# A mixer with routed experts on one NeuronCore: f's first half in a PSUM bank of its own, ranks a step later, and another order on all engines

## The chip, the cores and the metric

The kernel runs on one NeuronCore of a Trainium2 chip. The metric is device time in microseconds, lower is better. The engines are TensorE (PE), VectorE (DVE), ScalarE (ACT), GpSimd (POOL) and SyncE (SP); each runs its own instructions in order and waits on semaphores for the others.

## The reference, cut to what matters

```python
mod = (_silu(L0_c) @ L0_wmod).reshape(16, 6, 1, -1)
sa, ca, ga, sb, cb, gb = (mod[:, q] for q in range(6))
ga = (2 * (ga >= 0) - 1) * jnp.maximum(jnp.abs(ga), 0.25)       # gb likewise
h = _layernorm(x) * (1 + ca) + sa                               # x: [16, 512, 256]
i_raw, f_raw, g_raw = h @ Wi, h @ Wf, h @ Wg
i_raw, f_raw = causal conv of 4 taps, each channel by itself
forget = sigmoid(f_raw);  i = silu(i_raw) * (1 - forget)
h_t = forget_t * h_(t-1) + i_t                                  # scan over t
o = h_t * rsqrt(mean(h_t**2) + eps) * g_norm_weight * silu(g_raw)
x = x + ga * (o @ Wo)
h = _layernorm(x) * (1 + cb) + sb
logits = (layernorm(h) * gamma + beta) @ gate.T                 # 8 experts, the top 2 are used
y = sum over the two experts of  prob * (gelu(h @ w1[e].T) @ w2[e].T)
out = x + gb * y
```

## The kernel before

The work is one sequence of 512 tokens at a time (B = 16 sequences, T = 512, C = 256; M = 2 halves of the channels, J = 4 blocks of 128 tokens). Products in float16 are split in a high and a low part, three matmuls for each.

**The mixer** is a software pipeline over steps t = -1 to 17. In step t the engines work on five sequences at once: n = t+2 (statistics and normalising of x), a = t+1 (transposes, i and f projections, four taps, the first half of the scan), b = t (g projection, second half of the scan, product u, output projection, gate, residual, statistics), c = t-1 (normalised h2, its transposes, router scores, picks), d = t-2 (probabilities, ranks, scatter). The order on each engine is written out by hand, once per engine, in a function `step(t, s)`; `steps` unrolls the first and last steps and puts the others, two at a time, in a loop. The last three steps have own branches, `final(b)`, `final(c)`, `final(d)`.

What the change and the prediction touch:

- PE: transposes of xn (L1148), g and i projections (L1123 to L1125 with WPH, WPL), sums of squares (L1166), output projection into banks 4 and 5 (`opj`, L1175 to L1177), f's first half (L1123 to L1125 with WFH, WFL) into bank 4, transposes of h2 (L1190), f's second half into bank 5, router scores (L1202), rank counts (L1213, L1216). f waits for `attn_ok`, because it is written where VectorE still reads the output projection.
- DVE: u's products (L829, L832), probabilities (L839 to L850), ranks (L856 to L868), variance (L873), scale of h2 (L881), `attend` (L916, output projection times rms and gate), taps (L924), the correction of the first columns (`edge`, L937), statistics (L792, L796), the scan (L803, L806), logits (L974), picks (L979 to L996).
- POOL: the powers -1/2 (rms L632; L589 and L591 for three variances), the shift of h2 (L637), the residual X + attn (L646), eight scatters of h2's rows to `sorted_x` (L599, indirect DMA, 128 rows each), and the low part of the staged expert weights, WEL (L662).
- SP, in each step, after it has waited for the WEL subtraction: the next staged weights (L521), gate rows (L524), scale and shift rows (L531), the store of X (L546), the gain rows, which go into the last 256 columns of each row of h2 (L538), then x three steps ahead (L514). The first scatter waits for the gain rows of its sequence.

```python
                    if has(a):

                        stage_lo.wait(sp, b)
...
                        if not final(c):
                            scattered.wait(sp, c - 2)
                            gain_rows(h2[1 - s], c)
```

After the last scatter, rows that no token fills are written: padding behind each expert's tokens, and two spare blocks of 256 rows with their zeros in the output (SP, L562 to L569). **The experts** follow behind a barrier: 71 blocks of 256 rows, each read from `sorted_x`, transposed, multiplied, and added to the output by an indirect DMA (L1290).

Of the kernel before, what the change touches and what calls it, by code (L numbers as in the profile page):

```python
# [18 lines left out]
ALU = mybir.AluOpType  # L19
# [22 lines left out]
HW = TAPS + T  # L42
ARENA = 16000
# [21 lines left out]
def build(nc, x, wi, wf, wg, conv_i, conv_f, conv_f_rows, gnorm, wo, gamma, beta, gate, w12, c_t, wmod, out):  # L65
    with ExitStack() as ctx:
# [32 lines left out]
        minus_half = sb("minus_half", [P, J])  # L99
# [60 lines left out]
        KEPT_AT = ARENA - (J * C + J * 8 + 3 * J)  # L160
        assert at[0] <= KEPT_AT
        at = [KEPT_AT]
        xn = place(at, [J, C])
# [23 lines left out]
        pad_ok = sem("pad_ok")  # L187
        setup_dve = sem("setup_dve")

        with nc.Block() as block:  # L190
# [21 lines left out]
            def _(pool):  # L212
# [11 lines left out]
                               allow_small_or_imprecise_dtypes=True).then_inc(consts, 1)  # L224
                pool.wait_ge(consts, 8)
# [8 lines left out]
                nc.gpsimd.tensor_tensor(r1, v1, minus_half[:], ALU.pow).then_inc(rstd1.sem, 1)  # L234
                pool.wait_ge(consts, 10)

# [155 lines left out]
        h2 = [place(at, [J, ROW]) for _ in range(2)]  # L392
        bns2, bns3 = (place(at, [J, 6]) for _ in range(2))
        mv2, mv3 = (place(at, [J, 2]) for _ in range(2))
        r2, r3, rms = (place(at, [J]) for _ in range(3))
        v2, v3, v4 = (place(at, [J]) for _ in range(3))
# [12 lines left out]
        other_tag = place(at, [SUB, 2])  # L409
# [3 lines left out]
        forget = opj  # L413
        ssq = bank[6][:, 0:J]
# [4 lines left out]
        SOON, LATE = 2, 5  # L419
# [24 lines left out]
        zeroed, free_ok = sem("zeroed"), sem("free_ok")  # L444
        last_scaled, last_shifted = sem("last_scaled"), sem("last_shifted")
# [10 lines left out]
        EDGE = M * (TAPS - 2) + 2  # L456
# [14 lines left out]
        scored, var3, rstd3 = count("scored", 1), count("var3", 1), count("rstd3", 1)  # L471
# [9 lines left out]
        scattered = count("scattered", 16 * 2 * J)  # L481
# [12 lines left out]
        def has(n):  # L494

            return not isinstance(n, int) or 0 <= n < B

# [8 lines left out]
        with nc.Block() as block:  # L506

            @block.sync
            def _(sp):
                def step(t, s):  # L510
# [24 lines left out]
                    def gain_rows(rows, k):  # L535

                        gain_in.wait(sp, k - 1)
                        sp.dma_start(rows[:, :, GAIN:ROW],  # L538
                                     mod_rows[bass.ds(k, 1), 3 * C:4 * C].unsqueeze(1).to_broadcast([P, J, C])
                                     ).then_inc(gain_in.sem, 16)  # L540

                    if has(b) and not final(b):
                        scale_rows()
                    if has(c):
# [14 lines left out]
                steps(sp, step, ahead=4, behind=2)  # L559
# [4 lines left out]
                spare = sorted_x[E * REGION + BLK:E * REGION + 2 * BLK, :].rearrange("(s p) c -> p s c", p=P)  # L564
                sp.dma_start(spare[:, :, 0:TOKEN], padding[:, :, 0:TOKEN]).then_inc(padded, 16)
                sp.dma_start(spare[:, :, TOKEN:PICK + 1], other_tag).then_inc(padded, 16)
                sp.dma_start(spare[:, :, P1:ROW], padding[:, :, P1:ROW]).then_inc(padded, 16)
                for n in range(2):
                    sp.dma_start(out[N + n * BLK:N + (n + 1) * BLK, :].rearrange("(s p) c -> p s c", p=P),  # L569
                                 padding[:, :, 0:C]).then_inc(stored, 16)  # L570
# [5 lines left out]
                sp.wait_ge(padded, 16 * (E + 4))  # L576
                sp.wait_ge(stored, 16 * (B + 2))

            @block.gpsimd
            def _(pool):  # L580
# [4 lines left out]
                def rstd(n, moments, mv, v, var, r, ok):  # L585

                    moments.wait(pool, n)
                    settle()
                    nc.gpsimd.tensor_scalar(v, mv[:, :, 1], EPS, None, ALU.add).then_inc(var.sem, 1)  # L589
                    var.wait(pool, n)  # L590
                    nc.gpsimd.tensor_tensor(r, v, minus_half[:], ALU.pow).then_inc(ok.sem, 1)  # L591

                def step(t, s):
                    n, a, b, c, d = t + 2, t + 1, t, t - 1, t - 2

                    def scatter(buffer, pieces):

                        for i in pieces:
                            pool.indirect_dma_start(sorted_x, bass.IndirectOffsetOnAxis(ap=slots_b[s][:, i:i + 1], axis=0),  # L599
                                                    buffer[:, i % J], None).then_inc(scattered.sem, 16)  # L600

                    def scatter_begin(buffer, pieces):
# [4 lines left out]
                        gain_in.wait(pool, d)  # L607
# [3 lines left out]
                    if final(b):  # L611

                        rms_in.wait(pool, b)
                        nc.gpsimd.tensor_tensor(rms, v4, minus_half[:], ALU.pow).then_inc(rms_ok.sem, 1)
                        scatter_begin(h2[s], range(0, 2))
                        rstd(c, moments3, mv3, v3, var3, r3, rstd3)
                        scatter(h2[s], range(2, 4))
                        rstd(b, moments2, mv2, v2, var2, r2, rstd2)
                        scatter(h2[s], range(4, 2 * J))
                        return  # L620
                    if final(c):

                        scatter_begin(h2[s], range(0, 3))
                        rstd(c, moments3, mv3, v3, var3, r3, rstd3)
# [851 lines left out]
```

## Time and profile before

| | us |
|---|---|
| three runs, median (lowest to highest) | 1024.58 (1020.32 to 1025.73) |
| profiled execution, its own time | 1023.93 |
| its span, first to last instruction | 1021.9 |
| from the mixer's first transposes to the first scatter of step 2 | 32.9 to 119.2 |
| first scatter of step 2 to first scatter of step 15 | 119.2 to 539.1 |
| to the experts' first transposes | 539.1 to 598.9 |
| experts | 598.9 to 1021.9 |

The span is 2.0 us shorter than the execution's own time. An engine's busy time is the time in its instructions; a wait is the idle time ahead of an instruction, with the instruction or DMA that ended it. The granted clock of TensorE is given as a share of 2.4 GHz, so 0.50 is 1.2 GHz.

### The profile page before, as it was taken

The numbers are of one execution on the slowest core, as the hardware profiler recorded it, in microseconds if no ns is written. First come the engines' busy times: TensorE is split into PE (matmuls) and PEld (weight loads), VectorE is DVE, ScalarE is ACT, GpSimd is POOL, SyncE is SP. The second block draws the span as 40 slices with busy tenths as digits, with TensorE's granted clock in tenths as the row PEclk, the third lists the DMA queues.
The fourth block names the chain that finished last, engine by engine and source line by source line (L and its number), as shares of the span: only waits on it lengthen the run. The fifth ranks groups of instructions, "written<-read, shape, count | busy, mean of one in ns | idle before, by whom it ended". The sixth has DMA issues, their size and how long they took to land. (4 is left out here: it accounts for less than half of the span.)

```text
span 1021.9 us, 24340 instructions
## 1 busy us (share of the span) xinstructions
PE 848.3 (83%) x6272; PEld 628.5 (62%) x6273; DVE 724.9 (71%) x2271; ACT 398.0 (39%) x705; POOL 554.8 (54%) x441
## 2 busy tenths in 40 slices
PE   4698878878787879788782159999999999999995
PEld 3355545444444545454452148989898889899894
DVE  3678877877788777878877436776767667677773
ACT  3256556444654556354541012323232223233331
POOL 1034455865567555866664605565656555656565
PEclk9699998999899979999986569999999999999998
DMA  4201454344534444344448746677776776777674
GB/s 145 91 4 54 126 164 145 114 144 149 139 131 141 142 149 148 114 149 129 140 157 222 270 155 136 134 140 139 130 148 127 137 143 133 143 139 143 127 141 67
DMA packets 108461, 139.21 MB, mean 136 GB/s; under 512 B 10240, under 2 KB 93440, under 8 KB 108432
## 3 DMA queue, kind: packets, MB, share of 16 engines
q1 hardware_dynamic: 57344, 65.41, 23.8%
q0 software_dynamic: 30688, 52.45, 23.6%
q10 hardware_dynamic: 20400, 21.02, 7.3%
q8 instruction: 11, 0.18, 0.1%
q14 instruction: 18, 0.15, 0.1%
HBM read 72.15 MB, written 66.69 MB: 136 GB/s over the span
## 5 line engine op out<-in xcount | busy, mean ns | idle before, releaser
L1290 POOL DMA_INDIRECT out_x<-arena x142 | 232.2, 1635 | 199.9 <-DVE arena L1360 97.1
L599 POOL DMA_INDIRECT sorted_x<-arena x128 | 129.1, 1009 | 56.9 <-issue 41.7
L1432 PE MATMUL bank<-WEH,arena 128*128 x568 | 154.9, 273 | 3.4 <-DVE arena L1374 3.4
L1416 PE MATMUL bank<-arena,WEH 128*128 128x256 f16 x568 | 155.7, 274 | 0.1
L1417 PE MATMUL bank<-arena,WEH 128*128 128x256 f16 x568 | 155.6, 274 | 0.0
L1418 PE MATMUL bank<-arena,WEL 128*128 128x256 f16 x568 | 155.6, 274 | 0.0
L1433 PE MATMUL bank<-WEL,arena 128*128 x568 | 154.8, 273 | 0.0
L1434 PE MATMUL bank<-WEH,arena 128*128 x568 | 154.8, 273 | 0.0
L1330 ACT ACTIVATE arena<-bank 128x512 f32<-128x512 f32 x142 | 80.0, 595 | 147.2 <-PE bank L1418 92.2
L1123 PE MATMUL bank<-arena,WFH 128*128 128x512 f16 x256 | 101.0, 395 | 37.1 <-DVE arena L916 37.1
L632 POOL TENSOR_TENSOR arena<-arena,minus_half 128x4 f32<-128x4 f32 x15 | 28.9, 1927 | 147.4 <-DVE arena L873 147.4
L1320 ACT ACTIVATE arena<-bank 128x512 f16<-128x512 f32 x71 | 42.4, 597 | 164.1 <-PE bank L1403 164.1
L1124 PE MATMUL bank<-arena,WFH 128*128 128x512 f16 x256 | 99.9, 390 | 0.0
L1125 PE MATMUL bank<-arena,WFL 128*128 128x512 f16 x256 | 99.9, 390 | 0.0
L1374 DVE SCALAR_TENSOR_TENSOR arena<-arena 128x512 f16<-128x512 f32 x142 | 91.0, 680 | 0.0
L1370 DVE TENSOR_SCALAR arena<-arena 128x512 f16<-128x512 f32 x142 | 62.4, 473 | 21.5 <-ACT arena L1330 19.6
L736 ACT ACTIVATE arena<-bank 128x512 f32<-128x512 f32 x32 | 17.5, 594 | 150.3 <-PE bank L1190 150.3
L1360 DVE CAST arena<-arena 128x2 int32<-128x2 f32 x71 | 14.1, 198 | 85.4 <-DMA out_x<-arena 85.1
L1384 DVE SCALAR_TENSOR_TENSOR arena<-bank,arena 128x256 f32<-128x256 f32 x142 | 62.2, 479 | 11.9 <-PE bank L1434 4.2
L1123 PEld LDWEIGHTS bank<-arena,WFH 128*128 128x128 f16 x256 | 26.7, 104 | 68.5 <-DVE arena L916 41.0
L924 DVE SCALAR_TENSOR_TENSOR arena<-bank,conv_s,arena 128x511 f32<-128x511 f32 (+2 forms) x96 | 65.6, 739 | 3.6 <-ACT arena L724 3.6
L1403 PE MATMUL bank<-ident,arena 128*128 128x128 f32 x284 | 43.6, 277 | 27.3 <-DMA arena<-sorted_x 27.3
(196 smaller groups left out, 1967.7 us busy)
## 6 DMA issues: line engine op xcount, KB each, us to landing
arena<-sorted_x ACTq DMA_DIRECT2D x71, 260.0 KB
arena<-sorted_x SPq DMA_DIRECT2D x71, 256.0 KB
X<-in_x SPq DMA_DIRECT2D x16, 512.0 KB, 10.5
arena<-in_w SPq DMA_DIRECT2D x16, 512.0 KB, 3.3
out_x<-X SPq DMA_DIRECT2D x16, 512.0 KB, 5.5
arena<-mod_rows SPq DMA_DIRECT2D x16, 512.0 KB, 9.9
arena<-mod_rows SPq DMA_DIRECT2D x16, 256.0 KB, 4.6
sorted_x<-arena SPq DMA_DIRECT2D x5, 516.0 KB, 11.1
```

Of the source, the lines that this page charges most:

```text
L599: pool.indirect_dma_start(sorted_x, bass.IndirectOffsetOnAxis(ap=slots_b[s][:, i:i + 1], axis=0), buffer[:, i % J], None).then_inc(scatter ...
L1123: nc.tensor.matmul(dst, wh, hh[r][:, k, first:first + T], start=i == 0, stop=False)
L1124: nc.tensor.matmul(dst, wh, hl[r][:, k, first:first + T], start=False, stop=False)
L1125: last = nc.tensor.matmul(dst, wl, hh[r][:, k, first:first + T], start=False, stop=i == len(ways) - 1)
L1290: pool.indirect_dma_start(out, bass.IndirectOffsetOnAxis(ap=index[s][:, t:t + 1], axis=0), yo[s][:, t], None, compute_op=ALU.add).then_inc ...
L1374: nc.vector.scalar_tensor_tensor(flat(gl[s][:, 2 * n:2 * n + 2]), flat(gel[s][:, 2 * n:2 * n + 2]), S, flat(gh[s][:, 2 * n:2 * n + 2]), AL ...
L1416: nc.tensor.matmul(dst, WEH[:, cols], xh[s][:, m], start=m == 0, stop=False)
L1417: nc.tensor.matmul(dst, WEH[:, cols], xl[s][:, m], start=False, stop=False)
L1418: last = nc.tensor.matmul(dst, WEL[:, cols], xh[s][:, m], start=False, stop=m == M - 1)
L1432: nc.tensor.matmul(dst, gh[r][:, f, tok], WEH[:, cols], start=f == 0, stop=False)
L1433: nc.tensor.matmul(dst, gh[r][:, f, tok], WEL[:, cols], start=False, stop=False)
L1434: last = nc.tensor.matmul(dst, gl[r][:, f, tok], WEH[:, cols], start=False, stop=f == FC - 1)
```

## The change

- f's first half is written to bank 6, which was used only for the four sums of squares; these move to free columns of bank 7. It waits only for the scan of the sequence before. The second half's first three products now stand ahead of the transposes of h2, and three more behind them.
- The rank counts of a sequence are made in the next step, between the i projection and the sums of squares.
- On POOL the power for x's variance and one scatter stand ahead of the shift of h2 and the residual; the variances of x1 and h2 are raised to -1/2 by one instruction of eight columns; two scatters stand behind WEL.
- DVE: the correction of the first columns stands ahead of the taps, the last tap of the second half between the two parts of the scan; the statistics of x ahead of the ranks; scaling of h2 behind `attend`; logits apart from the picks.
- ACT: it writes the low pad too; the probabilities' tanh is a step later; h2's normalising stands behind u's high half; the first tanh and silu of the scan stand ahead of the copies of h2's transposes.
- The spare rows are zeroed and sent at the mixer's start, from the place of the second h2 buffer, which is first filled in step 2. Scatters count on one semaphore for each of the two buffers. In the last step SP issues the scale rows first and the last gain rows on a semaphore of their own.

```diff
         opj = bank[4:6]
-        forget = opj
-        ssq = bank[6][:, 0:J]
+        forget = [bank[6], opj[0]]
+        ssq = bank[7][:, 192:192 + J]
...
-        SOON, LATE = 2, 5
+        SOON, LATE = 3, 6
```

SP:

```diff
-                    if has(b) and not final(b):
+                    if has(b):
                         scale_rows()
...
                         if not final(c):
-                            scattered.wait(sp, c - 2)
-                            gain_rows(h2[1 - s], c)
+                            wait_scattered(sp, c - 2, 1 - s)
+                            gain_in.wait(sp, c - 1)
+                            if isinstance(c, int) and c == 1:
+                                sp.wait_ge(spare_out, 16 * 6)
+                            gain_rows(h2[1 - s], c, gain_in.sem)
...
-                        gain_rows(h2_last, b)
-                        scale_rows()
+                        gain_rows(h2_last, b, last_gain)
...
+                sp.dma_start(empty[0], spare_rows).then_inc(spare_out, 16)
...
                 steps(sp, step, ahead=4, behind=2)
-                sp.wait_ge(padding_ok, 2 + 2 * SUB)
-
-                sp.dma_start(sorted_x[E * REGION:E * REGION + BLK, :].rearrange("(s p) c -> p s c", p=P),
-                             padding).then_inc(padded, 16)
...
+                sp.wait_ge(padding_ok, 1 + SUB)
```

PE:

```diff
                     if has(a):
-                        attn_ok.wait(pe, b, J // 2)
+                        scanned.wait(pe, b, 1)
                         project_f(0, 1 - s, 0, M * TAPS)
+                        attn_ok.wait(pe, b, J // 2)
+                        project_f(1, 1 - s, 0, LEAD)
...
                     if has(a):
-                        attn_ok.wait(pe, b)
-                        project_f(1, 1 - s, 0, LEAD)
+                        project_f(1, 1 - s, LEAD, LATER)
```

POOL:

```diff
+                def rstd2_of(n, both):
+
+                    rows = slice(0, 2 * J if both else J)
+                    moments2.wait(pool, n)
+                    if both:
+                        moments3.wait(pool, n - 1)
+                    settle()
+                    nc.gpsimd.tensor_scalar(v23[:, rows], mv23[:, rows, 1], EPS, None, ALU.add).then_inc(var2.sem, 1)
+                    var2.wait(pool, n)
+                    nc.gpsimd.tensor_tensor(r23[:, rows], v23[:, rows], minus_half[:, rows], ALU.pow).then_inc(rstd2.sem, 1)
```

**GpSimd, the last step of the pipeline that has all parts (t = 14).** L632 and L638 are the power for rms, L637 and L688 the shift of h2, L599 and L646 the scatters, L646 and L695 the residual, L662 and L707 WEL. Before:

```order
L632 TENSOR_TENSOR arena<-arena,minus_half 128x4 [waits rms_in]
L637 TENSOR_TENSOR arena<-arena 128x4x256 [waits cs_in,scaled2]
L599 DMA sorted_x<-arena 68096x516 [waits gain_in,prob_ok,slot_ok,tagged]
L599 DMA sorted_x<-arena 68096x516
L646 TENSOR_TENSOR X<-X,arena 128x1024 [waits attn_ok]
L599 DMA sorted_x<-arena 68096x516 x3
L589 TENSOR_SCALAR arena<-arena 128x4 [waits moments3]
L591 TENSOR_TENSOR arena<-arena,minus_half 128x4 [waits var3]
L589 TENSOR_SCALAR arena<-arena 128x4 [waits moments2]
```

The second power, three more scatters and L662 follow. Now:

```order
L638 TENSOR_TENSOR arena<-arena,minus_half 128x4 [waits rms_in]
L646 DMA sorted_x<-arena 68096x516 [waits gain_in,prob_ok,slot_ok,tagged]
L688 TENSOR_TENSOR arena<-arena 128x4x256 [waits cs_in,scaled2]
L695 TENSOR_TENSOR X<-X,arena 128x1024 [waits attn_ok]
L646 DMA sorted_x<-arena 68096x516 x2
L622 TENSOR_SCALAR arena<-arena 128x8 [waits moments2,moments3]
L624 TENSOR_TENSOR arena<-arena,minus_half 128x8 [waits var2]
L646 DMA sorted_x<-arena 68096x516 x3
L707 TENSOR_TENSOR WEL<-arena,WEH 128x1024 [waits stage_scaled]
L646 DMA sorted_x<-arena 68096x516 x2
```

The shift of h2 has moved behind the first scatter, which waits for `gain_in`; two scatters have moved behind WEL. In the steps that have a sequence n, its power stood behind the residual (L646) and now stands ahead of the first scatter.

**TensorE, the same step, around the transposes of h2** (L1190, now L1259). L1123 to L1125 and L1179 to L1181 are f's products. Before:

```order
L1124 MATMUL bank<-arena,WFH 128x512
L1125 MATMUL bank<-arena,WFL 128x512
L1190 MATMUL bank<-ident,arena 128x128 [waits h2_ok,h_lo]
L1190 MATMUL bank<-ident,arena 128x128 x7
L1123 MATMUL bank<-arena,WFH 128x512 [waits attn_ok]
```

Now:

```order
L1179 MATMUL bank<-arena,WFH 128x512 [waits attn_ok]
L1180 MATMUL bank<-arena,WFH 128x512
L1181 MATMUL bank<-arena,WFL 128x512
L1179 MATMUL bank<-arena,WFH 128x512
L1180 MATMUL bank<-arena,WFH 128x512
L1181 MATMUL bank<-arena,WFL 128x512
L1179 MATMUL bank<-arena,WFH 128x512
L1180 MATMUL bank<-arena,WFH 128x512
L1181 MATMUL bank<-arena,WFL 128x512
L1259 MATMUL bank<-ident,arena 128x128 [waits h2_ok,h_lo]
```

The nine products of f's second half that wait for `attend` have moved ahead of the transposes.

## Rows read from the trace of the kernel before

**Rows 1.** The page: span, and the line of the engines' busy time.

```profile
span 1021.9 us, 24340 instructions
PE 848.3 (83%) x6272; PEld 628.5 (62%) x6273; DVE 724.9 (71%) x2271; ACT 398.0 (39%) x705; POOL 554.8 (54%) x441
```

**Rows 2.** By stretch: PE, PEld, DVE, ACT, POOL busy; clock, DMA share, GB/s.

```profile
32.90:119.20 86.30, 77.03 (x426) 43.33 (x427) 60.59 (x168) 48.52 (x85) 25.93 (x21) 0.93 0.24 72
119.20:539.10 419.90, 342.71 (x2035) 204.34 (x2033) 330.20 (x1124) 213.91 (x383) 265.54 (x231) 0.91 0.45 140
539.10:598.90 59.80, 8.57 (x68) 7.82 (x69) 28.95 (x138) 5.09 (x10) 28.09 (x30) 0.54 0.75 239
598.90:1021.90 423.00, 407.63 (x3692) 365.07 (x3692) 288.23 (x781) 122.31 (x213) 232.24 (x142) 0.98 0.70 132
```

**Rows 3.** Timeline of POOL: first scatter of step 2 and of step 15.

```profile
119.21 1.23 POOL L599 DMA_INDIRECT sorted_x<-arena  x1 [0.37 <-issue]
...
539.14 1.04 POOL L599 DMA_INDIRECT sorted_x<-arena  x1 [3.15 <-DMA arena<-mod_rows]
```

**Rows 4.** Timeline of PE: start, duration, and in brackets the wait before.

```profile
313.20 0.39 PE L1123 MATMUL bank<-arena,WFH 128*128 128x512 f16 x1 [2.96 <-DVE arena L916]
...
330.64 0.18 PE L1213 MATMUL bank<-arena,before 128*128 128x8 f16 x1 [4.31 <-DVE arena L996]
...
331.03 1.95 PE L1148 MATMUL bank<-ident,arena 128*128 128x128 f32 x8
```

**Rows 5.** Timeline of POOL, from one first scatter to the next.

```profile
315.87 1.04 POOL L599 DMA_INDIRECT sorted_x<-arena  x1 [1.52 <-DMA arena<-mod_rows]
...
320.86 1.05 POOL L591 TENSOR_TENSOR arena<-arena,minus_half 128x4 f32<-128x4 f32 x1
...
323.50 0.97 POOL L599 DMA_INDIRECT sorted_x<-arena  x1 [0.31 <-issue]
...
325.77 0.25 POOL L589 TENSOR_SCALAR arena<-arena 128x4 f32<-128x4 f32 x1
...
332.32 2.14 POOL L662 TENSOR_TENSOR WEL<-arena,WEH 128x1024 f32 x1
...
345.76 2.34 POOL L637 TENSOR_TENSOR arena<-arena 128x1024 f32<-128x1024 f32 x1
348.46 1.04 POOL L599 DMA_INDIRECT sorted_x<-arena  x1 [0.36 <-issue]
```

**Rows 6.** Timeline of SP's queue: issues in step 2 and in the same interval.

```profile
104.18 0.50 SPq L538 DMA_DIRECT2D arena<-mod_rows  x1
...
334.73 0.35 SPq L521 DMA_DIRECT2D arena<-in_w  x1
...
337.62 0.39 SPq L538 DMA_DIRECT2D arena<-mod_rows  x1
```

**Rows 7.** The line of the gain rows (L538).

```profile
DMA to landing us min/median/max: 8.0/9.9/11.0
```

**Rows 8.** The software queue on the page; two stretches around the gain rows.

```profile
q0 software_dynamic: 30688, 52.45, 23.6%
...
302.70:305.20 2.50, 2.50 (x13) 0.99 (x11) 2.47 (x4) 2.50 (x6) 0.00 (x0) 1.00 0.58 200
305.20:315.90 10.70, 7.71 (x55) 5.37 (x54) 8.24 (x30) 4.61 (x7) 4.43 (x3) 1.00 0.79 186
```

**Rows 9.** Timeline of DVE: five taps of one step.

```profile
315.63 3.38 DVE L924 SCALAR_TENSOR_TENSOR arena<-bank,conv_s,arena 128x511 f32<-128x511 f32 x5
```

**Rows 10.** Timelines of POOL, DVE, PE in the last steps.

```profile
564.56 0.97 POOL L599 DMA_INDIRECT sorted_x<-arena  x1 [9.66 <-issue]
568.31 0.62 DVE L974 SCALAR_TENSOR_TENSOR arena<-bank,arena,gate_b 128x8 f32<-128x8 f32 x4 [6.31 <-POOL arena L591]
573.72 0.15 DVE L1086 CAST arena<-base 1x8 int32<-1x8 f32 x1
598.90 1.12 PE L1403 MATMUL bank<-ident,arena 128*128 128x128 f32 x4 [27.02 <-DMA arena<-sorted_x]
```

More of the change, by code:

```diff
@@ L42 @@
 HW = TAPS + T
+SPARE_AT = 12064
 ARENA = 16000
@@ L480, in build @@
         tagged = count("tagged", 3)
-        scattered = count("scattered", 16 * 2 * J)
+        scattered = [sem(f"scattered{p}") for p in range(2)]
         def steps(eng, step, ahead=2, behind=1):
@@ L663, in step @@
                                                 ALU.subtract).then_inc(stage_lo.sem, 1)
+                    if has(d):
+                        scatter(h2[s], range(LATE, 2 * J))
                 steps(pool, step)
-                scattered.wait(pool, B - 1)
+                for n in (B - 2, B - 1):
+                    wait_scattered(pool, n, n % 2)
             @block.scalar
@@ L717, in step @@
                             nc.scalar.activation(uh[:, m], sg[:, m], ACT.Copy, scale=S).then_inc(u_hi.sem, 1)
+                    if has(c) and not final(c):
+                        off2_ok.wait(act, c)
+                        rstd2.wait(act, c)
+                        wait_scattered(act, c - 2, 1 - s)
+                        if isinstance(c, int) and c == 1:
+                            act.wait_ge(spare_out, 16 * 6)
+                        for j in range(J):
+                            normalise(j)
                     if has(a):
@@ L1159, in step @@
                             project(0, m, 1 - s)
+                    if has(d):
+                        hot2_ok.wait(pe, d)
+                        score_in.wait(pe, d)
+                        for j in range(J):
+                            for i in range(j + 1):
+                                nc.tensor.matmul(ahead[:, j * E:(j + 1) * E], (before if i == j else ones16)[:],
+                                                 hot2[:, i], start=i == 0, stop=i == j)
+                        for j in range(J):
+                            last = nc.tensor.matmul(total, ones16[:], hot2[:, j], start=j == 0, stop=j == J - 1)
+                        last.then_inc(counted.sem, 1)
                     if has(b):
@@ L1205, in step @@
                     if has(a):
-                        project_f(1, 1 - s, LEAD, M * TAPS)
-                    if has(c):
-                        hot2_ok.wait(pe, c)
-                        score_in.wait(pe, c)
-                        for j in range(J):
-                            for i in range(j + 1):
-                                nc.tensor.matmul(ahead[:, j * E:(j + 1) * E], (before if i == j else ones16)[:],
-                                                 hot2[:, i], start=i == 0, stop=i == j)
-                        for j in range(J):
-                            last = nc.tensor.matmul(total, ones16[:], hot2[:, j], start=j == 0, stop=j == J - 1)
-                        last.then_inc(counted.sem, 1)
+                        project_f(1, 1 - s, LATER, M * TAPS)
                 steps(pe, step)
```

298 lines of the change are left out of this document (162 added, 136 removed).

## The prediction

> **What bounds the kernel now.** I read the page first [rows 1]: no engine is near its limit over the whole span. The table by stretch [rows 2] says where that holds. The expert stage (598.9 to 1021.9 us) is TensorE's, 407.6 of 423.0 us busy, and the change leaves its code alone. The mixer is different. Between the first scatter of step 2 (119.21) and that of step 15 (539.14) lie 13 intervals of 32.3 us [rows 2, 3]. TensorE is busy 342.7 us of them (26.4 an interval), VectorE 330.2 (25.4), GpSimd 265.5 (20.4), ScalarE 213.9 (16.5). So about 6 us of each interval belong to no engine: a chain of waits that closes on itself from step to step. Then come 59.8 us in which TensorE works 8.6 [rows 2].
>
> The obvious waits are TensorE's [rows 4]: 2.96 us before f's first half, for VectorE to empty the output banks (L916), and 4.31 us before the rank counts, for VectorE's picks (L996); after it the transposes run 1.95 us at the lower level of the clock. The change aims at both. But I ask what closes the ring, and I find it on the queues. Take one interval of GpSimd [rows 5]: first scatter at 315.87, the WEL subtraction from 332.32 to 334.46. SP had waited for that: it issues the next staged weights at 334.73 and, behind gate rows, scale rows and the store of X, the gain rows at 337.62 [rows 6]. The next step's first scatter waits for these (the gain is part of the row scattered) and starts at 348.46, 10.84 later; they take 8.0 to 11.0 us to land, median 9.9 [rows 7]. So 18.59 + 3.16 + 10.84 = 32.59, the whole interval: **a ring scatter, WEL, SP, gain rows, scatter**. In the interval shown the add on h2 (L637) started at 345.76 and ended only just before [rows 5], so compute and the ring are close.
>
> **The change, part by part, on that ring.** GpSimd's share of 18.59 us: the power for the next x (L589, L591) moves ahead of the first scatter: 0.25 + 0.08 + 1.05 and 0.2 of turnaround, -1.58 [rows 5]. Inside the ring stood all eight scatters (2, 3, 3); now six (1, 2, 3), the last two stand behind WEL: 2 x 1.27 = -2.54 (0.97 and a gap of 0.30, [rows 5]). The shift add on h2 (L637) moves in behind the first scatter, so it now waits for the gain rows too: +2.34 [rows 5]. The two variance powers become one of eight columns. No row has eight columns: one of four takes 1.05, a cheap four-column operation 0.25 [rows 5], so eight cost between 1.05 and 2.1. I take 1.85 (0.8 for each four columns on top of 0.25), since a power costs so much more than an add: -0.55; bounds -1.35 and -0.3. Sum: 18.59 becomes 16.26, **-2.33**.
>
> SP's 3.16: same order of issues, one semaphore for two; 0.
>
> The landing: two scatters now go out together with the SP's burst. The software queue took 23.6% of the span for 52.45 MB [rows 8], 4.6 us a MB, so two scatters of 0.264 MB are 2.4 us of all engines. In the 2.5 us before the gain rows' issue the engines are 58% busy, in the 10.7 after it 79% [rows 8]: 3.3 us are free, but in pieces. Bounds 0 and +2.4; I take **+0.8**, nearer the free end. The Trainium skill ("DMA: Bandwidth & Descriptors", Queues, rings and completion order) has each DMA engine take turns packet by packet between its queues. By that the burst would give way for all of the 2.4 us and the sum below would end at 1014; this is a rival. No run here shows it yet.
>
> An interval thus loses 1.53 us, 13 of them **20 us**.
>
> What is off the ring: f's first half in bank 6 removes the 2.96, ranks a step later the 4.31 [rows 4]; with the ring standing these are not gained but turn up as a wait of TensorE for h2 (its transposes now hang on the add behind the gain rows). The edge correction ahead of the taps, the low pad on ScalarE, the pair-probability tanh a step later and h2's normalising behind u's high half only change places on engines with idle time (ScalarE is 51% busy, [rows 2]): 0; with that cover gone, 0.2 us each for the pads, and for the normalising its own four operations in front of the scaling.
>
> Would compute allow 30.8 us? Its own new ring goes from h2 ready over VectorE's statistics, picks, next step's products, attend and scaling back to the add: 25.4 of work less the taps that fall outside (3.38 for five, [rows 9]) and edges, 21.9; plus the add 2.34; plus waits I put at 0.8 (u's high half), 1.1 (output projection) and 2.6 (scores, on a TensorE that has just waited): 28.7. Below 30.8, so the DMA ring stays the later one, by 2 us.
>
> Start: in step 1 to 2 the gain rows went out at 104.18 [rows 6] and the scatter came 15.0 later (119.21), 4.2 more than in the ring: there compute was last, and there the two TensorE waits count: **-4** (0 to -6). The six spare-row transfers (1.54 MB) now stand on SP ahead of x for step 2, of staged weights and gate rows of step 0. The DMA is 24% busy in that stretch [rows 2], and these are wanted only some 20 us later. 0; with no cover 1.54 MB at 132 to 239 GB/s is 6 to 12 us, once. GpSimd's new memsets fall in its idle time before the first statistics.
>
> End: from 539.1 the last two steps hang on GpSimd, which stands 9.66 us before a scatter [rows 10], in a stretch with the DMA 75% busy [rows 2] and the spare rows just queued. VectorE waits 6.31 us there for the power [rows 10], the final ranks come at 573.7, experts' first transposes at 598.9. Without the spare rows, and with the scale rows of the last step issued early, I let the stall go except what takes its place: one more scatter ahead of the power, 1.27, and scores at the low clock, some 1.4. **-7** (0 to -9).
>
> Sum: 1023.93 (this execution; the median of the runs shown is 0.65 higher) - 20 - 4 - 7 = **993 us**. Unknowns at their ends: best 13 x 3.13 + 6 + 9 = 56 less, 968; worst -2.08 + 2.4 an interval, nothing at the ends, 1028.
>
> **Rivals.**
> - The gain rows stop being last, and compute sets 28.7 us: needs landing at the short end (8.0, [rows 7]) or earlier issue. 13 x 3.6 + 11 = 58 less, 966. For it: a spread of 3 us in landing. Against: the burst ahead of them is unchanged.
> - The two scatters push the burst by their whole 2.4 us: interval -2.33 + 2.4, nothing gained on the ring; 11 from start and end, some 1014. The same if TensorE's wait only moves to h2 and compute rises to 32.3.
> - **Slower.** The h2 add now waits for the gain rows, and behind it the X add, TensorE's transposes, both statistics. If the burst beside scatters lands 4 us later (13.9 to 15 us instead of 9.9 to 11), the interval is +1.7, 13 x 1.7 - 11 = +11, 1035. It decides at 3.2 us: below it start and end pay, above it the kernel is slower. Against: total bytes per interval are the same, DMA 45% busy [rows 2].
>
> **Numbers.** Forecast (985 to 1008) 0.55; compute ring 0.18; scatters in the way 0.19; slower 0.08. A difference of 0.5% (5 us) is about what a measurement of this kernel can tell from none. Faster by more than that is the first two and most of the third, 0.85; within it 0.08; slower 0.07. The range from 966 to 1017 takes in the compute ring and most of the third case, and leaves out some 0.16.
>
> **What would show it.** The interval between first scatters at 30.8 us (29 to 31.7), with the first scatter waiting for the gain rows in nearly every step and GpSimd idle before it; scatter to end of WEL 16.3; issue of gain rows to scatter 11 to 12; the eight-column power near 1.85. TensorE: no wait before f's first half and the ranks, 2 to 4 us before the h2 transposes. The 9.66 us stall gone. Wrong if the first scatter no longer waits for the DMA, or if issue to scatter is above 13 us.

## The result, and the profile after

The changed kernel takes 1012.2 us (median of four runs, 1009.2 to 1013.4) against 1025.2 for the one before on the same chip: ratio 0.9876, 95% interval 0.9839 to 0.9913. It is faster, by 13 us where 31 were forecast, and the interval does not reach 1. The profiled execution took 1012.4 us, its span is 1009.7.

The table by stretch, cut at the same events as [rows 2] (columns: stretch, its length, then the busy time of PE, weight load, DVE, ACT and POOL, the granted clock, the DMA share, GB/s):

```profile
core 0: us, PE busy (x) PEld busy (x) DVE busy (x) ACT busy (x) POOL busy (x), PEclk, DMA share, GB/s
31.90:112.50 80.60, 75.16 (x432) 43.51 (x433) 61.49 (x168) 49.12 (x89) 22.58 (x20) 0.95 0.34 97
112.50:494.60 382.10, 320.05 (x1916) 192.53 (x1914) 303.77 (x1024) 200.69 (x366) 230.08 (x191) 0.92 0.48 142
494.60:535.40 40.80, 22.58 (x122) 14.69 (x120) 29.04 (x86) 18.26 (x30) 19.34 (x17) 0.73 0.44 119
535.40:591.20 55.80, 8.88 (x63) 8.12 (x63) 27.42 (x132) 4.90 (x9) 26.05 (x28) 0.50 0.64 224
591.20:1009.70 418.50, 405.89 (x3692) 364.85 (x3692) 289.04 (x781) 125.04 (x213) 227.94 (x142) 0.99 0.70 134
```

Against the kernel before: the mixer starts 1.0 us sooner; the start goes from 86.3 to 80.6; the twelve intervals between the first scatters of steps 2 and 14 from 390.4 to 382.1; **the thirteenth from 29.5 to 40.8**; the end from 59.8 to 55.8; the experts, whose code is the same, from 423.0 to 418.5. The last is not put down to the change: that stretch took 418.5 to 424.1 us in eight profiles of this study, with no order in them, and the changed kernel's is the shortest. Without it the change gains 7.7 us of span, not 12.2.

GpSimd in the interval that answers to [rows 5] (columns: start, duration, engine, line, operation; in brackets the idle time before it and what ended it):

```profile
305.03 1.08 POOL L646 DMA_INDIRECT sorted_x<-arena  x1 [6.38 <-DMA arena<-mod_rows]
306.14 2.36 POOL L688 TENSOR_TENSOR arena<-arena 128x1024 f32<-128x1024 f32 x1
...
313.62 1.67 POOL L624 TENSOR_TENSOR arena<-arena,minus_half 128x8 f32<-128x8 f32 x1
...
319.12 2.14 POOL L707 TENSOR_TENSOR WEL<-arena,WEH 128x1024 f32 x1
321.43 0.99 POOL L646 DMA_INDIRECT sorted_x<-arena  x1 [0.17 <-issue]
322.72 1.02 POOL L646 DMA_INDIRECT sorted_x<-arena  x1 [0.31 <-issue]
...
336.84 1.08 POOL L646 DMA_INDIRECT sorted_x<-arena  x1 [6.93 <-DMA arena<-mod_rows]
```

SP in it, which answers to [rows 6]; the last row is the gain rows:

```profile
321.64 0.35 SPq L543 DMA_DIRECT2D arena<-in_w  x1
...
324.40 0.39 SPq L559 DMA_DIRECT2D arena<-mod_rows  x1
```

First scatter to the end of WEL 16.23 us (before 18.59), to the gain rows' issue 3.14, to the next first scatter 12.44: the ring of the forecast stands. Over the eleven steps in the middle the three parts have a mean of 16.30 + 2.71 + 12.76 = 31.77 us, and before 18.59 + 2.71 + 11.30 = 32.60. The first scatter waits for the gain rows with GpSimd idle 9 times, 65.7 us in sum; in the kernel before it did 8 times, but only 13.2 us in sum, so there the engines were hardly sooner than the landing. They land in 11.5 us (median of nine) where [rows 7] have 9.9:

```profile
issues: line engine op xcount, KB each, median us to landing
arena<-in_w SPq DMA_DIRECT2D x10, 512.0 KB, 3.9
out_x<-X SPq DMA_DIRECT2D x9, 512.0 KB, 6.8
arena<-mod_rows SPq DMA_DIRECT2D x9, 512.0 KB, 11.5
```

The waits between 112 and 535 us, with the sum, number and longest of each, show one that no part of the sum had:

```profile
engine line waited for: us in total, times, longest us
ACT arena L729 <- DMA sorted_x<-arena: 87.6, 13, 12.3
POOL sorted_x L646 <- DMA arena<-mod_rows: 65.7, 9, 8.7
...
PE bank L1259 <- POOL arena L688: 43.5, 10, 6.5
...
DVE arena L926 <- ACT arena L729: 30.9, 9, 9.2
```

TensorE has no wait before f's first half or the ranks; as forecast it waits before the transposes of h2 (L1259, 43.5 us in ten, 4.4 each where 2 to 4 were forecast). But ScalarE, which normalises h2 into the buffer from which rows were scattered (L729), now waits for these scatters to land, since two of them leave after WEL, beside SP's burst. It stands up to 12.3 us, and VectorE's scaling (L926) and all behind it stand with it. ScalarE in the thirteenth interval:

```profile
526.77 2.07 ACT L729 ACTIVATE arena<-X,arena 128x256 f32<-128x256 f32 x4 [10.30 <-DMA sorted_x<-arena]
```

From the start of the last of the eight scatters to this normalising it is 6.2 to 8.2 us in ten of the thirteen steps, and 12.3, 12.4 and 10.4 in the first and the last two. VectorE in the last two steps that have this scaling as a whole:

```profile
496.02 1.23 DVE L926 TENSOR_TENSOR arena<-arena 128x1024 f32<-128x1024 f32 x1 [7.23 <-ACT arena L729]
528.88 1.23 DVE L926 TENSOR_TENSOR arena<-arena 128x1024 f32<-128x1024 f32 x1 [9.19 <-ACT arena L729]
```

And GpSimd's stall at the end, 9.66 us in [rows 10], is still there without the spare rows:

```profile
556.32 0.97 POOL L646 DMA_INDIRECT sorted_x<-arena  x1 [8.25 <-issue]
```

### The profile page after: what moved, and what is told of

Its sections match the earlier page's. It is cut to its first block and busy times, and to the rows that moved or that the text cites. A ratio compares the mean times of both kernels' runs of the same rounds, so it can differ in the third digit from the quotient of the medians.

```text
span 1009.7 us, 24352 instructions
## 1 busy us (share of the span) xinstructions
PE 845.1 (84%) x6272; PEld 631.4 (63%) x6273; DVE 727.7 (72%) x2252; ACT 406.1 (40%) x721; POOL 530.4 (53%) x418
## 5 line engine op out<-in xcount | busy, mean ns | idle before, releaser
L1349 POOL DMA_INDIRECT out_x<-arena x142 | 227.9, 1605 | 199.9 <-DMA out_x<-arena 82.1
L646 POOL DMA_INDIRECT sorted_x<-arena x128 | 130.1, 1016 | 113.5 <-DMA arena<-mod_rows 65.7
L1389 ACT ACTIVATE arena<-bank 128x512 f32<-128x512 f32 x142 | 82.8, 597 | 116.8 <-PE bank L1477 93.6
L1179 PE MATMUL bank<-arena,WFH 128*128 128x512 f16 x256 | 102.6, 401 | 0.0
L1180 PE MATMUL bank<-arena,WFH 128*128 128x512 f16 x256 | 102.3, 400 | 0.0
L1181 PE MATMUL bank<-arena,WFL 128*128 128x512 f16 x256 | 101.6, 397 | 0.0
L1179 PE MATMUL bank<-arena,WPH 128*128 128x512 f16 x128 | 52.9, 413 | 28.7 <-DVE arena L865 28.7
L1259 PE MATMUL bank<-ident,arena 128*128 128x128 f32 x128 | 25.4, 364 | 58.4 <-POOL arena L688 43.5
L729 ACT ACTIVATE arena<-X,arena 128x256 f32 (+1 forms) x64 | 33.2, 589 | 94.2 <-DMA sorted_x<-arena 87.6
L1462 PE MATMUL bank<-ident,arena 128*128 128x128 f32 x284 | 43.6, 277 | 27.2 <-DMA arena<-sorted_x 27.2
L638 POOL TENSOR_TENSOR arena<-arena,minus_half 128x4 f32<-128x4 f32 x16 | 16.6, 1034 | 84.9 <-DVE arena L918 84.9
```

Source lines behind the costliest of these rows:

```text
L1179: nc.tensor.matmul(dst, wh, hh[r][:, k, first:first + T], start=i == 0, stop=False)
L1180: nc.tensor.matmul(dst, wh, hl[r][:, k, first:first + T], start=False, stop=False)
L1181: last = nc.tensor.matmul(dst, wl, hh[r][:, k, first:first + T], start=False, stop=i == len(ways) - 1)
L1349: pool.indirect_dma_start(out, bass.IndirectOffsetOnAxis(ap=index[s][:, t:t + 1], axis=0), yo[s][:, t], None, compute_op=ALU.add).then_inc ...
```

## The experiments

**Theory A**: two rings over DMA landings close the interval, one over the gain rows, one over the scatters that free the h2 buffer; the change's savings on the engines count only once these are gone. **Theory B**: the engines' own chain, with f or VectorE in it, closes it. All kernels compute the whole result. Times are medians. The runs were made on four chips, and "before" was 1022 to 1026 us beside them, so differences of 1 to 3 us between two kernels of different chips are within what the chips differ by.

### Open the rings one at a time

SP issues the gain rows at the head of its step, ahead of the wait for WEL (e1):

```diff
+                    if has(c) and not final(c):
+                        wait_scattered(sp, c - 2, 1 - s)
+                        gain_in.wait(sp, c - 1)
+                        if isinstance(c, int) and c == 1:
+                            sp.wait_ge(spare_out, 16 * 6)
+                        gain_rows(h2[1 - s], c, gain_in.sem)
                     if has(t + 3):
                         x_in.wait(sp, n)
...
-                        if not final(c):
...
-                            gain_rows(h2[1 - s], c, gain_in.sem)
```

> The changed kernel, with the gain rows issued by SP at the head of its step, before it waits for the WEL subtraction (as soon as the scatters of two sequences before have landed). Theory A (two rings over DMA landings set the interval: the gain rows, and the two scatters behind WEL that hold the h2 buffer): the first scatter no longer waits for the gain rows, the interval falls from 31.8 to 29 to 30 us, 975 to 990 us in all. Theory B (compute sets the interval, the landings only show up as the last of several equal waits): no gain over 5 us, 1007 to 1015.

All scatters stand ahead of WEL (e2), and both edits together (e5):

```diff
-        SOON, LATE = 3, 6
+        SOON, LATE = 3, 8
```

> The changed kernel, with the last two scatters put back ahead of the WEL subtraction. Theory A: issue to landing of the gain rows falls back from 11.9 to about 10 us, but 2.5 us come back into the ring ahead of WEL, so intervals of 32 to 32.7 us (+6 to +10 in sum); ScalarE's wait for landed scatters before it normalises h2 falls below 2 us a step, and with it the interval of 40.8 us from step 14 to 15 falls to about 31 (-10). In all 1005 to 1018. Theory B: the same intervals as in the changed kernel, 1012.

> Both edits at once: gain rows at the head of SP's step, and all scatters ahead of WEL. Theory A: neither landing is on a ring any more, and the interval falls to that of compute, 28.5 to 29.5 us, with 31 from step 14 to 15: 960 to 978 us. Theory B: 1007 to 1015.

Measured: e1 **962.3** (ratio 0.9378, 0.9324 to 0.9433), e2 **1013.1** (0.9881, 0.9827 to 0.9935), e5 **951.0** (0.9282, 0.9229 to 0.9334). One issue moved up on SP is worth 50 us, nearly four times the change itself, and more than was expected; e1 and e5 lie below the ranges of both theories. The second ring is worth nothing while the first stands, 11 us behind it. The time of e2 can't tell theory A from B, but its intervals do, as A has them: the twelve take 387.4 us instead of 382.1, the thirteenth 31.7 instead of 40.8, and what that makes shorter is taken up by the end and by experts of 421.4 us for 418.5. e2 also prices the two scatters beside the burst: its parts are 18.77 + 2.71 + 10.79 us, so they put 12.76 - 10.79 = **1.97 us** on the gain rows' way. DMA issues of e2:

```profile
issues: line engine op xcount, KB each, median us to landing
arena<-in_w SPq DMA_DIRECT2D x9, 512.0 KB, 3.2
out_x<-X SPq DMA_DIRECT2D x9, 512.0 KB, 5.2
arena<-mod_rows SPq DMA_DIRECT2D x9, 512.0 KB, 9.9
```

Why is e1 worth so much? The first scatter of a step waits for gain rows that SP issued in the step before. In the changed kernel they leave there near the end, behind WEL; in e1 and e5 at the head, which comes right behind the last burst. SP's queue in e5, from the scale rows on (the stage and the gate rows stand ahead of them):

```profile
325.28 0.33 SPq L565 DMA_DIRECT2D arena<-mod_rows  x1
325.84 0.41 SPq L573 DMA_DIRECT2D out_x<-X  x1
327.03 0.38 SPq L536 DMA_DIRECT2D arena<-mod_rows  x1
327.91 0.71 SPq L548 DMA_DIRECT2D X<-in_x  x1
```

The gain rows (L536) still stand between the store and x and still take 11.0 us to land (median). What has changed is the deadline: from their issue to the scatter that needs them it is 32 to 33 us in the middle steps, and 12.76 in the changed kernel.

In e5 the interval is 27.6 us, 28.7 having been estimated for the engines' chain. Three intervals of it: VectorE works 26.2 of 27.8 us, TensorE 25.4.

```profile
304.00:331.70 27.70, 25.13 (x158) 15.33 (x156) 26.44 (x87) 16.90 (x31) 19.07 (x16) 0.94 0.49 167
331.70:359.30 27.60, 24.49 (x150) 15.44 (x149) 26.65 (x86) 17.01 (x31) 19.10 (x17) 0.88 0.54 167
359.30:387.30 28.00, 26.46 (x171) 16.08 (x170) 25.55 (x87) 16.79 (x31) 19.06 (x17) 1.00 0.62 167
sum 83.30, PE 76.08 PEld 46.84 DVE 78.64 ACT 50.69 POOL 57.23; mean PE 25.36 PEld 15.61 DVE 26.21 ACT 16.90 POOL 19.08
```

### The thirteenth interval

Only in the unrolled step t = 14 do the last two scatters stand ahead of WEL (e7):

```diff
+                    late = 2 * J if isinstance(d, int) and d >= B - 5 else LATE
                     if has(d):
-                        scatter(h2[s], range(SOON, LATE))
+                        scatter(h2[s], range(SOON, late))
```

> The changed kernel, but in the one unrolled step that writes out sequence 12 (the last step with scatters behind WEL) the last two scatters stand ahead of WEL. Theory A (the 11.3 us that the interval from step 14 to step 15 grew by come from ScalarE's normalising, which waits for the landing of those two scatters, 10 to 12 us late beside SyncE's burst): that interval falls from 40.8 us to 31 to 34, the first expert's read comes 5 to 9 us sooner, and the time is 1003 to 1008 us, all else the same. Theory D (the interval is long because SyncE's last bursts of gain rows land late, whatever the scatters do): 1010 to 1014 us.

The interval falls from 40.8 to 31.6 us (first scatters at 493.54 and 525.15), the experts' first transposes come 8.6 us sooner (582.61). Both are as theory A says. The time is **1009.1** (1008.1 to 1010.5), only 3 us less and just outside A's 1003 to 1008: the experts took 423.7 us in this profile and 418.5 in that of the changed kernel, and the sum of the forecast has no term for that. Why they differ was not found. The stall came back longer:

```profile
547.73 0.97 POOL L646 DMA_INDIRECT sorted_x<-arena  x1 [9.87 <-issue]
```

### The spare rows

The same zeros are sent once more at the old place (e8): the two blocks without their tags, and the output's.

```diff
                 sp.wait_ge(padding_ok, 1 + SUB)
+                for n in range(2):
+                    sp.dma_start(empty[n][:, :, 0:TOKEN], padding[:, :, 0:TOKEN]).then_inc(padded, 16)
+                    sp.dma_start(empty[n][:, :, P1:ROW], padding[:, :, P1:ROW]).then_inc(padded, 16)
...
+                                 padding[:, :, 0:C]).then_inc(padded, 16)
```

> The changed kernel, but the spare rows (six transfers, 2.6 MB: the same zeros that the start already wrote, without the tags) are written once more at the end of the mixer, where the kernel before wrote them. Theory A (their place is worth nothing, since the 10th scatter from the first of step 15 stands 8.25 us in the changed kernel and 9.66 in the one before, with and without them): 1010 to 1016 us. Theory E (they delay the padding and the experts' first rows by their time on the DMA engines): 1018 to 1024 us.

**1013.3** (1009.6 to 1016.7): their place is worth nothing that can be measured (the six transfers are 1.5 MB, not 2.6; SP issued them from 543.7 on, ahead of the stall); the stall is 8.44 us there, 8.25 without them. In e1, where the last step's burst holds 512 KB less, it is 3.20, in e5 4.11; but in e4, with the whole burst, it is 5.79. Its cause was not isolated.

### f's bank

The bank stays, but f's first half waits for `attend` again (e4 in the changed kernel, e6 in e5):

```diff
                         scanned.wait(pe, b, 1)
+                        attn_ok.wait(pe, b, J // 2)
                         project_f(0, 1 - s, 0, M * TAPS)
```

> The changed kernel, with TensorE waiting again for the first half of attend ahead of f's first half, though it is written to bank 6. Theory A: TensorE has 5 us of idle time an interval ahead of h2's transposes, so the wait only moves there: 1010 to 1016 us. Theory B: 2 to 3 us in each of 14 steps come back, 1040 to 1055.

> The fastest version so far (gain rows early, all scatters ahead of WEL; 951.0 us), but f's first half waits again for attend, as it had to before the change. Theory A (f's bank was worth nothing only because TensorE waited further on anyway): now it costs 1 to 3 us in each of 14 steps: 960 to 990 us. Theory C (VectorE, busy 26.5 of 27.6 us of an interval, sets the floor and TensorE has the slack): 949 to 955 us.

e4 **1012.5** against 1012.2, e6 **951.3** (950.8 to 954.8) against 951.0. In e6 TensorE's wait comes back, 1.8 us in each of twelve steps, and costs nothing that can be measured, as theory C has it and not A, whose number was 960 or more: TensorE has the slack. The 2.96 us of [rows 4] was no price.

### What the rest is worth without the first ring

The kernel before with early gain rows (e3); with the ranks a step later as well (e10); e5 with the ranks back at the end of the step (e9). The block that e10 moves, and e9 moves back:

```diff
                             evac.wait(pe, b, 2 * M + m + 1)
                             project(0, m, 1 - s)
+                    if has(d):
+                        hot2_ok.wait(pe, d)
+                        score_in.wait(pe, d)
...
+                        last.then_inc(counted.sem, 1)
```

> The kernel before, with nothing of the change, but SyncE issues a step's gain rows at the head of the step, ahead of its wait for the stage. Theory A (in both kernels the loop is closed by the landing of the gain rows, and the rest of the change only pays once that is gone): the kernel before falls too, but less than the changed one with both moves (951), since f's bank, the ranks and GpSimd's longer share still stand: 965 to 990 us. Theory C (the rest of the change is worth nothing even then; the vector engine or TensorE alone sets the floor): 947 to 955 us. If the ring over the gain rows were a thing of the changed kernel only: 1015 to 1025 us.

> The kernel before with early gain rows (1010.0 us), plus one part of the change: TensorE counts the ranks a step later, behind the i projection. Theory F: the wait of 2.1 us ahead of the ranks goes and the interval falls from 31.5 to 29 to 30 us: 975 to 992 us. Theory G (VectorE and GpSimd, whose orders are still those of before, close the interval: f waits 2.9 us for attend, attend for GpSimd's power): the wait only moves, 1000 to 1012 us.

> The fastest version so far (gain rows early, all scatters ahead of WEL; 951.0 us), but TensorE counts the ranks at the end of the step that made the picks, as in the kernel before. Theory F (what the change is worth lies in the ranks: in the kernel before with early gain rows, 1010 us, TensorE still stands 2.1 us ahead of the ranks, and behind them come xn's transposes and both projections): in the fastest version the picks come about 3 us behind the last matmul of f, so TensorE stands 2 to 3 us in each step and the interval grows from 27.6 to 29.5 to 31 us: 980 to 1000 us. Theory C (VectorE sets the floor and TensorE has 2.2 us of slack): 950 to 960 us.

e3 **1010.0** (1006.0 to 1011.5): the kernel before gains only some 14 us, against both theories' numbers. It had a second chain of nearly the same length, over the engines: the middle eleven intervals are still 30.4 to 33.4 us, with a mean of 32.1 for 32.6, TensorE standing for `attend` and for the picks. So in the kernel before theory B is nearly as true as A. TensorE's waits in e3:

```profile
PE bank L1123 <- DVE arena L916: 8.8, 3, 3.0
PE bank L1213 <- DVE arena L996: 8.0, 3, 3.0
```

e10 **995.9** (993.8 to 999.6), e9 **963.3** (960.1 to 964.1): the ranks are worth 14.1 us in the one kernel and 12.3 in the other (13 and 10 by the ratios to the kernel before beside them), each between the numbers of its two theories. So with the gain rows early the change is worth 1010.0 - 962.3 = 48 us and not 13; the ranks are 10 to 14 of it, f's wait next to nothing; the rest, the new orders on VectorE, ScalarE and GpSimd above all, was not taken apart.

The two scatters behind WEL alone, in the kernel before (e13):

```diff
                     if has(d):
-                        scatter(h2[s], range(LATE, 2 * J))
+                        scatter(h2[s], range(LATE, 2 * J - 2))
...
                                                 ALU.subtract).then_inc(stage_lo.sem, 1)
+                    if has(d):
+                        scatter(h2[s], range(2 * J - 2, 2 * J))
```

> The kernel before, with one part of the change: GpSimd's last two scatters of a step stand behind WEL. Theory A (the ring over the gain rows closes the interval of 32.5 us; GpSimd's share falls by 2.5 us, the landing grows by the 1.9 us that the changed kernel shows against its version with all scatters ahead, 12.4 to 10.5 us): the interval falls by 0.6 us, but the last steps grow by ScalarE's wait for the late landing: 1012 to 1028 us. If the landing grew by the 0.8 us of the forecast: 1000 to 1008 us.

**1070.8** (ratio 1.0471, 1.0436 to 1.0506), 48 us slower, far outside both forecasts. The interval is 36.2 us, and it is not the gain rows that close it, since no first scatter waits for them, but the engines' chain. Two things lengthened it. ScalarE's normalising waits 28.1 us in 13 for the landing (1.5 in 2 before), and in this kernel's order it stands between the two silus of the g projection, on which u hangs:

```profile
356.11 1.09 ACT L683 ACTIVATE arena<-X,arena 128x256 f32 x2 [0.57 <-DMA sorted_x<-arena]
```

And WEL, 2.5 us sooner, now runs beside VectorE's picks, where a small add ends only with it: 1.66 us, to 349.02, WEL to 348.96. Over the 16 steps the add has a median of 1.87 us, up to 2.58. VectorE in e13:

```profile
347.36 1.66 DVE L987 TENSOR_TENSOR arena<-arena 128x32 f32<-128x32 f32 x1
```

And the same add in the kernel before:

```profile
362.20 0.17 DVE L985 TENSOR_TENSOR arena<-arena 128x32 f32<-128x32 f32 x1
```

The Trainium skill ("SBUF — State Buffer", SBUF: two separate sides) says that VectorE and GpSimd share a port to the buffer; the pair of rows agrees. The two add up to some 50 us over the steps, half and half, which is the size of the loss; neither was taken away by itself. So it is likely, but not shown, that the changed kernel bears its late scatters only because of orders for which the forecast gave 0, h2's normalising behind u's high half among them.

### The order inside the burst

The changed kernel with the gain rows first in the burst (e12), gate rows and then gain rows first (e14), and the last with all scatters ahead of WEL (e15):

```diff
                         stage_lo.wait(sp, b)
+                        if has(c) and not final(c):
...
+                            gain_rows(h2[1 - s], c, gain_in.sem)
                         stage_in.wait(sp, b)
                         sp.dma_start(w_stage, w12[bass.ds(a * P, P), :]).then_inc(stage_in.sem, 16)
```

> The changed kernel, but the gain rows are the first transfer of SyncE's burst and not the fifth; the burst starts where it did. Theory A: the gain rows are issued 2.6 us sooner and have only the two scatters beside them, so that they land 6 to 7 us sooner against GpSimd's WEL; the ring over the gain rows opens (16.2 + 9) and the scatters' landing for ScalarE closes the interval, as where they were issued at the head of the step (962.3): 960 to 975 us. Rival (the two scatters alone hold the gain rows up, not their place in the burst): 995 to 1010 us.

> The changed kernel, with SyncE's burst in the order gate rows, gain rows, stage, the rest (the run with the gain rows first had 1023.1 us: attend waited 4.9 us for the gate rows, ScalarE's normalising 10.1 us for the landing of the two scatters behind WEL). Theory J (the second ring, over the landing of the two scatters, closed that run's interval of 32.6 us, since a scatter beside the burst lands some 11 us late, and the gate rows only seemed to): 1012 to 1024 us, with ScalarE still waiting 9 to 10 us a step. Theory K (the gate rows closed it): 965 to 985 us.

> As the one with gate rows and gain rows at the head of the burst, and all scatters ahead of WEL. Theory J: both landings are off the path, only the gain rows' own remains (19 us of GpSimd, about 1 us of SyncE, 8 to 9 us of landing make 28 to 29 us): 955 to 975 us. If it stays above 1000 us, neither landing was what closed the interval and theory A falls.

e12 **1023.1** (1020.9 to 1026.6), e14 **1028.2** (1025.2 to 1030.0), e15 **1007.6** (1004.3 to 1008.6): e12 is above the ranges of both its theories, e15 some 33 us above that of J, e14 4 us above it. The gain rows do come sooner in e12, 10.2 us from issue to the scatter (mean of eleven) for 12.76, but all else in the burst comes later. DMA issues of e12, gain rows and stage:

```profile
arena<-mod_rows SPq DMA_DIRECT2D x9, 512.0 KB, 9.1
arena<-in_w SPq DMA_DIRECT2D x9, 512.0 KB, 10.3
```

The gain rows take 9.1 us even at the head of the burst. The stage, of the same size, takes 3.9 at the head (in the changed kernel) and 10.3 behind the gain rows. VectorE's `attend` in e12, and ScalarE's normalising:

```profile
307.52 1.66 DVE L967 SCALAR_TENSOR_TENSOR arena<-bank,arena 128x256 f32<-128x256 f32 x4 [4.94 <-DMA arena<-mod_rows]
```

```profile
307.45 2.07 ACT L735 ACTIVATE arena<-X,arena 128x256 f32 x4 [10.08 <-DMA sorted_x<-arena]
```

In e14 the gate rows are mended and ScalarE waits 33.2 us in three steps for the scatters (theory J). In e15 that is gone too, and yet it stays above 1000; the waits of three steps say why:

```profile
ACT WEH L796 <- DMA arena<-in_w: 19.4, 3, 6.6
POOL sorted_x L652 <- DMA arena<-mod_rows: 15.0, 4, 4.1
...
DVE arena L932 <- DMA arena<-mod_rows: 10.6, 3, 3.8
```

The stage, the gain rows and the scale rows are all waited for. By the mark set for e15 theory A falls in its narrow form, two landings. What fits all three: **as long as the gain rows leave behind a WEL and the next step wants them, they and whatever stands behind them in the burst of 2.4 MB land some 9 to 12 us after their issue, and a new order only chooses who waits**. That it is not the size of the burst alone is seen in e5, where the same six transfers leave together and nobody waits for the gain rows. A kernel with less in the burst and the old deadline was not run.

### One that should have been faster

In e5 VectorE's two products of u take 3.36, 3.82 and 2.06 us in the three intervals shown, beside WEL, and 1.39 in the kernel before. WEL is held back for u's low half (e11):

```diff
                         stage_scaled.wait(pool, b)
+                        if has(a):
+                            u_lo.wait(pool, a)
```

> The fastest version so far (951.0 us), but GpSimd's WEL waits for u's low half of the next sequence, so that it no longer runs beside VectorE's two products of u (3.82 us there, 1.39 us for the same two beside an idle GpSimd in the kernel before). Theory H (VectorE sets the floor of 27.6 us, and these 2.4 us are lost to GpSimd beside it): interval 25.5 to 27 us, 915 to 943 us. Rival (TensorE, busy 25.4 us, or SyncE's burst, which now starts some 4 us later, closes the interval instead): 945 to 965 us.

**968.0** (964.2 to 970.1), 17 us slower than e5 and 3 above the rival's range. The products are short again, 0.69 us each at most, as the edit meant. But the first scatter of step 2 comes 7.7 us later (120.2 for 112.5), the twelve intervals take 8.3 us more, and ScalarE waits 9.1 us in three steps for the stage, since the burst starts later with WEL. The fastest version stays e5.

## Why the forecast was off

Against the forecast's terms, in us of the profiled spans:

| term | forecast | measured |
|---|---|---|
| start | -4 | -5.7, and -1.0 ahead of it |
| intervals 1 to 12 | -18.4 | -8.3 |
| interval 13 | -1.5 | +11.3 |
| end | -7 | -4.0 |
| experts | 0 | -4.5 |
| sum | -30.9 | -12.2 |

- **The ring was right for the changed kernel**: scatter, WEL, SP, gain rows, scatter; e1 shows it by 50 us. For the kernel before it was half the truth: opened there (e3), it gives 14 us. GpSimd's share came to 16.23 to 16.30, forecast 16.26; the power of eight columns took 1.67, taken as 1.85. SP's share stood still.
- **The landing failed: "I take +0.8, nearer the free end".** The two scatters cost 1.97 us (after against e2), near the other bound of 2.4. Against the kernel before, the way from issue to scatter grew by 1.46 only, since there the engines already held the scatter back by 0.5 (11.30 for e2's 10.79). So an interval lost 0.83 us where 1.53 were forecast. The rule that each DMA engine takes turns packet by packet between its queues (the Trainium skill, "DMA: Bandwidth & Descriptors", Queues, rings and completion order) gave 2.4 and 1014 us in the forecast: the trace agrees with it in direction, and 1.97 is most of that size. With engines 79% busy in the 10.7 us after the issue, free time "in pieces" was no cover. That rival, at 0.19, comes within 2 us of the time, but partly by luck: the intervals 1 to 12 did gain, the interval 13 lost more than that, and 4.5 us of the span come from the experts.
- **The largest miss, 12.8 us, was not asked: what the two scatters themselves hold.** "An interval thus loses 1.53 us, 13 of them" took the last as one like the others. The sum followed what waits for the gain rows, but not who waits for the scatters' landing. ScalarE's normalising does (87.6 us in 13), and where the ring doesn't hide it, in the interval 13, it costs 9 us (e7) of the 11.3. The line "for the normalising its own four operations in front of the scaling" priced its work and not its wait.
- **The end: "I let the stall go".** It has 8.25 us for 9.66, with the spare rows gone, and sending them again changes nothing (e8). They were a neighbour of the stall, not its cause.
- f's bank and the ranks at 0 while the ring stands: right for f (e4; and 0.3 even without the ring, e6); for the ranks not run in the changed kernel itself, 10 to 14 us once the gain rows are early. The engines' chain was put at 28.7; the interval of e5 is 27.6.

## What to carry to other kernels

When a ring runs over a DMA, first ask which issue in the burst could leave before the wait that heads it: that one move was worth 50 us, the whole change 13. It didn't make the transfer faster, it gave it an interval more until somebody wants it. For each transfer that is moved, ask three things: what waits for it, what it pushes, and which buffer it holds until it lands. A wait found beside a suspect is not yet caused by it, and a part priced at 0 may be what another part stands on: the two late scatters, put alone into the kernel before, cost 48 us.

## What was not expected of the hardware

- Two scatters of 0.264 MB in GpSimd's queue, issued 1.7 and 3.0 us ahead of the gain rows, delay these by 1.97 us, in a stretch with free DMA time on average; beside the burst they themselves keep their buffer 6 to 12 us from the start of the last one, 7.4 in the median.
- The gain rows, 512 KB that write one row of 1 KB four times into each of 128 partitions, take 9.1 us to land at the head of a burst (e12), and the staged weights, of the same size, 3.9 (the changed kernel). Why was not isolated.
- A VectorE add of 128x32 took 1.66 us, ending with a GpSimd subtraction, for 0.17 alone; the edge correction (L937, L968) falls from a median of 0.57 to 0.17 and the power for rms from 1.96 to 1.04 in the new order; that they ran beside the other engine's large instructions before is the likely reason, not one that was tried by itself.
- The last 24 scatters stand at their tenth for 3.2 to 9.9 us in every kernel, for nothing that the trace shows. It is shorter where SP's last burst is smaller (3.20 in e1 for 8.25, 4.11 in e5 for 8.22 in e2, 7.30 in e3 for 9.66), but in e4, with the same burst, it is 5.79. This stays open.
